# Gated linear attention block: first output tile ahead of the attention product, and another order of the last batch

## The edit

Three parts. In every body after the first, TensorE does the first output tile of the batch before ahead of the attention product. In the last body and behind it, the order of work on TensorE, VectorE, ScalarE and GpSimd is another: VectorE reads the attention result after `q_inverse`, the third and fourth output tiles of batch 14 come after the y product and behind two waits (`centred_ready`, `hhi_ready`), and the last low part of h goes to VectorE. The last batch's normalisation and modulation are two VectorE operations, (y - mean) * scale row, then * rstd + shift row, where there were one on ScalarE and two on VectorE. The transpose of h in the queue waits for one output tile of the batch before that, where it waited for all four.

```diff
@@ -290,8 +292,11 @@
 
             def turn_h(j, t):
                 if j:
-                    sync.wait_ge(out_done, NT * j)
-                sync.wait_ge(hlo_ready, NT * j + t + 1)
+                    sync.wait_ge(out_done, NT * (j - 1) + t + 1)
+                if j == B - 1 and t == NT - 1:
+                    sync.wait_ge(lastlow_ready, 1)
+                else:
+                    sync.wait_ge(hlo_ready, NT * j + t + 1)
                 turn(hT, h_split, t, h_turned[t])
 
             def store(j):
@@ -388,9 +393,19 @@
                 pool.wait_ge(yneg_ready, chains + 1)
                 nc.gpsimd.tensor_tensor(y_off[:, lanes], y_root[:, lanes], y_neg[:, lanes], ALU.mult).then_inc(yrstd_ready, 1)
 
-            def residual(n):
+            def last_rstd_of_y(lanes, count, chains):
+
+                n = lanes.stop - lanes.start
+                pool.wait_ge(ymv_ready, count)
+                nc.gpsimd.tensor_tensor(y_var[:, lanes], y_mv[:, lanes, 1], v_eps.to_broadcast([P, n]), ALU.add).then_inc(yvar_ready, 1)
+                pool.wait_ge(yvar_ready, chains + 1)
+                nc.gpsimd.tensor_tensor(y_root[:, lanes], y_var[:, lanes], half_power[:, lanes], ALU.pow).then_inc(yroot_ready, 1)
+                pool.wait_ge(yroot_ready, chains + 1)
+                nc.gpsimd.tensor_tensor(y_rstd[:, lanes], y_root[:, lanes], x_scale[:, lanes], ALU.mult).then_inc(yrstd_ready, 1)
+
+            def residual(n, tiles=range(NT)):
                 pool.wait_ge(xhat_ready, NT * (n + 1))
-                for t in range(NT):
+                for t in tiles:
                     nc.gpsimd.tensor_tensor(xin[:, n % NX, t, :], xin[:, n % NX, t, :], bo_all[:], ALU.add).then_inc(xres_ready, 1)
 
             rstd_of_x(0)
@@ -443,23 +458,22 @@
                 if i == 1:
                     pool.wait_ge(bias_loaded, 16 * 3)
                     residual(0)
-                elif i == B - 1:
-                    residual(i)
-                q_low(i, 0)
-                if i + 2 < B:
-                    rstd_of_x(i + 2)
-                for t in range(1, NT):
+                for t in range(NT):
                     q_low(i, t)
-                if i < B - 1:
-                    residual(i)
+                    if t == 0 and i + 2 < B:
+                        rstd_of_x(i + 2)
+                    if i == B - 1 and t < 2:
+                        residual(i, (t,))
+                residual(i, range(2, NT) if i == B - 1 else range(NT))
 
             first_body()
             for i in range(1, B):
                 body(i)
-            rstd_of_y(slice(0, 2), NT * (B - 1) + 2, B - 1)
-            rstd_of_y(slice(2, 4), NT * (B - 1) + 4, B)
-            for t in range(NT):
-                h_low(B - 1, t)
+            last_rstd_of_y(slice(0, 2), NT * (B - 1) + 2, B - 1)
+            h_low(B - 1, 0)
+            last_rstd_of_y(slice(2, 4), NT * (B - 1) + 4, B)
+            h_low(B - 1, 1)
+            h_low(B - 1, 2)
 
         @block.scalar
         def _(act):
@@ -527,9 +541,7 @@
             weight_hi("q", wq_raw, wq_hi)
 
             def y_normalise(j, t):
-                if j == B - 1:
-                    act.wait_ge(yrstd_ready, 2 * j + 2 * (t // 2 + 1))
-                elif t == 0:
+                if t == 0:
                     act.wait_ge(yrstd_ready, 2 * j + 2)
                 nc.scalar.activation(yhat[:, t, :], yhat[:, t, :], ACT.Identity, scale=y_rstd[:, t:t + 1],
                                      bias=y_off[:, t:t + 1]).then_inc(yhat_ready, 1)
@@ -638,8 +650,12 @@
                 v_high(i, 3)
                 for t in range(3):
                     q_exp_high(i, t)
-                att_high(i)
-                q_exp_high(i, 3)
+                if i == B - 1:
+                    q_exp_high(i, 3)
+                    att_high(i)
+                else:
+                    att_high(i)
+                    q_exp_high(i, 3)
                 if i + 1 < B:
                     mask_penalty(i + 1)
                 if i + 2 < B:
@@ -650,8 +666,6 @@
             for i in range(1, B):
                 body(i)
             for pair in ((0, 1), (2, 3)):
-                for t in pair:
-                    y_normalise(B - 1, t)
                 for t in pair:
                     half_tanh(B - 1, t)
                 for t in pair:
@@ -911,6 +925,8 @@
                 dve.wait_ge(y_done, NT * i + t + 1)
                 nc.vector.tensor_tensor(yhat[:, t, :].rearrange("p (h d) -> p h d", h=H), HIGH[t][:].rearrange("p (h d) -> p h d", h=H),
                                         q_inv[:, t, :].unsqueeze(2).to_broadcast([P, H, DH]), ALU.mult).then_inc(y_ready, 1)
+
+            def y_statistics(i, t):
                 dve.wait_ge(y_ready, NT * i + t + 1)
                 nc.vector.bn_stats(y_stats[:, t, :], yhat[:, t, :]).then_inc(ystat_ready, 1)
@@ -975,6 +991,7 @@
                 dve.wait_ge(qinv_ready, 1)
                 for t in range(NT):
                     y_out(0, t)
+                    y_statistics(0, t)
                 for t in range(NT):
                     y_moment(0, t)
                 for t in range(NT):
@@ -1033,21 +1050,28 @@
                 q_total(i, 1)
                 k_inverse(i)
                 q_out_max(i, 3)
-                attention_out(i)
-                q_total(i, 2)
-                result(i - 1, 0, LOW)
-                attention_low(i)
                 if more:
+                    attention_out(i)
+                    q_total(i, 2)
+                    result(i - 1, 0, LOW)
+                    attention_low(i)
                     result(i - 1, 1, LOW)
-                q_total(i, 3)
-                q_inverse(i)
-                if more:
+                    q_total(i, 3)
+                    q_inverse(i)
                     result(i - 1, 2, LOW)
                     result(i - 1, 3, LOW)
+                else:
+                    q_total(i, 2)
+                    result(i - 1, 0, LOW)
+                    q_total(i, 3)
+                    q_inverse(i)
+                    attention_out(i)
+                    attention_low(i)
                 dve.wait_ge(qinv_ready, i + 1)
                 if more:
                     for t in range(NT):
                         y_out(i, t)
+                        y_statistics(i, t)
                     for t in range(NT):
                         y_moment(i, t)
@@ -1056,26 +1080,47 @@
                 body(i)
             last = B - 1
 
+            def centred(t):
+                if t == 0:
+                    dve.wait_ge(mod_loaded, 16 * B)
+                dve.wait_ge(ymv_ready, NT * last + t + 1)
+                nc.vector.scalar_tensor_tensor(out=yhat[:, t, :], in0=yhat[:, t, :], scalar=y_mv[:, t, 0:1], in1=mod_all[:, 0, :],
+                                               op0=ALU.subtract, op1=ALU.mult).then_inc(centred_ready, 1)
+
             def modulated(t):
-                scaled(last, t)
-                dve.wait_ge(scaled_ready, NT * last + t + 1)
-                nc.vector.tensor_tensor(yhat[:, t, :], yhat[:, t, :], mod_all[:, 1, :], ALU.add).then_inc(lastmod_ready, 1)
-
-            for pair in ((0, 1), (2, 3)):
-                for t in pair:
-                    y_out(last, t)
-                for t in pair:
-                    y_moment(last, t)
+                dve.wait_ge(centred_ready, t + 1)
+                dve.wait_ge(yrstd_ready, 2 * last + t // 2 + 1)
+                nc.vector.scalar_tensor_tensor(out=yhat[:, t, :], in0=yhat[:, t, :], scalar=y_rstd[:, t:t + 1], in1=mod_all[:, 1, :],
+                                               op0=ALU.mult, op1=ALU.add).then_inc(lastmod_ready, 1)
+
+            def y_taken(t):
+                y_out(last, t)
+                y_statistics(last, t)
+
+            y_taken(0)
+            y_taken(1)
+            y_moment(last, 0)
+            y_moment(last, 1)
+            centred(0)
+            centred(1)
             modulated(0)
             modulated(1)
-            result(last - 1, 1, LOW)
+            y_taken(2)
             silu(last, 0)
             silu(last, 1)
+            y_taken(3)
+            y_moment(last, 2)
+            y_moment(last, 3)
+            centred(2)
+            centred(3)
+            result(last - 1, 1, LOW)
             modulated(2)
             modulated(3)
             result(last - 1, 2, LOW)
             silu(last, 2)
             silu(last, 3)
+            dve.wait_ge(hhi_ready, NT * B)
+            nc.vector.tensor_tensor(h_split[:, NT - 1, LO], h[:, NT - 1, :], h_split[:, NT - 1, HI], ALU.subtract).then_inc(lastlow_ready, 1)
             result(last - 1, 3, LOW)
             for t in range(NT):
                 result(last, t, HIGH)
@@ -1272,18 +1317,20 @@
                     v_product(i, t)
                 for t in range(NT):
                     q_product(i, t)
+
+                out_product(i - 1, 0, LOW)
                 attention_products(i)
-                last_body = i == B - 1
-                for t in range(1 if last_body else NT):
```

(13 more changed lines are left out.)

## What the kernel has to compute

```python
xn = _ln(x, ln_w, ln_b)
q = softmax((xn @ Wq + bq).reshape(b, t, h, dh), axis=-1)
k = softmax((xn @ Wk + bk + (1.0 - src_mask) * -1e6).reshape(b, t, h, dh), axis=1)
v = ((xn @ Wv + bv) * src_mask).reshape(b, t, h, dh)
att = einsum('bnhd,bnhl->bhdl', k, v)
y = einsum('bnhd,bhdl->bnhl', q, att).reshape(b, t, d)
scale, shift = split(silu(emb) @ W_emb + b_emb, 2)
hh = _ln(y, ln2_w, ln2_b) * (1.0 + scale) + shift
return x + silu(hh) @ W_out + b_out
```

## Where the time went without the edit

| what | us |
|---|---|
| median of 3 runs | 848.56 (846.68 to 850.09) |
| the profiled execution's own time | 851.19 |
| its span in the profile | 849.4 |
| PE (TensorE matmul) busy | 786.2 (93%) |
| DVE (VectorE) busy | 722.8 (85%) |
| ACT (ScalarE) busy | 530.4 (62%) |
| POOL (GpSimd) busy | 471.6 (56%) |
| mean granted TensorE clock | 0.975 of full speed |

### Profiler output for the unedited kernel

How to read it: one execution, slowest core, us unless ns; L and a number is a source line. 1 busy time by engine, 2 the same in 40 slices (tenths; PEclk the granted TensorE clock), 3 DMA queues, 4 the chain that set the end, 5 groups by cost and what they waited for, 6 DMA issues and landing times.

```text
span 849.4 us, 13613 instructions
## 1 busy us (share of the span) xinstructions
PE 786.2 (93%) x4723; PEld 399.9 (47%) x4723; DVE 722.8 (85%) x1342; ACT 530.4 (62%) x1216; POOL 471.6 (56%) x504
## 2 busy tenths in 40 slices
PE   3779598999999899999999999999999999999976
PEld 1234445545454545545454544545454545555542
DVE  5498898898989889898989889898988899887884
ACT  2155587477575857577576857577576857584652
POOL 2033477565566565665666555655666555655832
PEclk9898799999999999999999999999999999999998
DMA  8932756687667677676658667576657766473635
GB/s 315 283 75 44 196 92 124 158 149 174 126 169 134 135 152 143 161 149 172 119 147 161 141 150 143 161 149 168 121 148 159 139 155 142 113 149 87 125 51 149
DMA packets 296781, 123.76 MB, mean 146 GB/s; under 512 B 272044, under 2 KB 272760, under 8 KB 296712
## 3 DMA queue, kind: packets, MB, share of 16 engines
q1 hardware_dynamic: 294816, 117.28, 62.9%
q10 hardware_dynamic: 1896, 5.61, 1.7%
HBM read 38.90 MB, written 16.84 MB: 66 GB/s over the span
## 4 chain that ended last, share of the span: by engine, by line
PE 71%; DVE 14%; ACT 5%; DMA 4%; issue 3%; SPq 1%; POOL 1%; DVEq 0%; ACTq 0%; POOLq 0%
PE bank L1087 69%; ACT q L578 2%; DMA qT<-kq_split 1%; DVE v_lo L851 1%; DMA h<-in_L_cond_Wk 1%; DVE yhat L858 1%; SPq L236 1%; PE bank L1156 1%; DVE y_stats L915 1%; DVE yhat L912 1%; DVE xh_split L690 1%; DMA xT<-xh_split 1%; DVE kT L833 1%; ACT kq_split L580 1%; DVE q_max L870 1%
## 5 line engine op out<-in xcount | busy, mean ns | idle before, releaser
L1087 PE MATMUL bank<-wo_hi,hT 128*128 128x512 f16 x512 | 157.5, 384 | 5.8 <-DMA hT<-xh_split 5.8
L1087 PE MATMUL bank<-wv_hi,xT 128*128 128x512 f16 x512 | 156.8, 383 | 0.0
L1087 PE MATMUL bank<-wq_hi,xT 128*128 128x512 f16 x512 | 155.4, 379 | 0.0
L578 ACT ACTIVATE q<-q,q_bias 128x64 f32<-128x64 f32 x512 | 128.8, 333 | 24.6 <-DVE q_bias L872 24.2
L1087 PE MATMUL bank<-xT,wk_hi 128*128 128x512 f16 x480 | 142.9, 379 | 0.0
L416 POOL TENSOR_TENSOR kq_split<-q,kq_split 128x512 f16<-128x512 f32 x64 | 74.1, 1158 | 101.9 <-ACT kq_split L580 101.9
L404 POOL TENSOR_TENSOR yhat<-yhat,mod_all 128x512 f32<-128x512 f32 x60 | 88.0, 1477 | 53.5 <-DVE yhat L858 53.5
L412 POOL TENSOR_TENSOR kq_split<-kT,kq_split 128x512 f16<-128x512 f32 x64 | 80.4, 1265 | 61.0 <-ACT kq_split L565 60.8
L408 POOL TENSOR_TENSOR xh_split<-h,xh_split 128x512 f16<-128x512 f32 x64 | 80.1, 1261 | 56.4 <-ACT xh_split L553 56.4
L534 ACT ACTIVATE yhat<-yhat,y_off,y_rstd 128x512 f32<-128x512 f32 x64 | 46.9, 802 | 88.3 <-POOL y_off L389 88.3
L1087 PE MATMUL bank<-wo_lo,hT 128*128 128x512 f16 x256 | 98.2, 384 | 0.0
(11 more groups left out here) (179 smaller groups left out, 1566.2 us busy)
## 6 DMA issues: line engine op xcount, KB each, us to landing
xin<-in_x SPq DMA_DIRECT2D x15, 1024.0 KB, 5.5
out<-xin SPq DMA_DIRECT2D x15, 1024.0 KB, 4.9
mod_all<-mod_rows_scratch SPq DMA_DIRECT2D x16, 512.0 KB, 4.3
mask_raw<-in_mask_BxSx_fk SPq DMA_DIRECT2D x15, 256.0 KB, 5.3
xin<-in_L_cond_W_emb ACTq DMA_DIRECT2D x2, 1024.0 KB, 16.8
xin<-in_x SPq DMA_DIRECT2D x4, 256.0 KB, 3.7
h<-in_L_cond_Wk SPq DMA_DIRECT2D x4, 256.0 KB, 9.2
yhat<-in_L_cond_Wq ACTq DMA_DIRECT2D x1, 1024.0 KB, 12.0
```

The costliest lines, as they stand in the source:

```text
L578: nc.scalar.activation(head, head, ACT.Exp, bias=q_bias[:, t, e:e + 1]).then_inc(qexp_ready, 1)
L1087: last = nc.tensor.matmul(dst, left, right, start=(n == 0), stop=(n == len(pairs) - 1))
```

## Forecast, written ahead of the run

TensorE was taken to bound the middle batches, with one hole per batch before the attention product. 848.56 - 10.8 (holes) - 2.7 (tail) = 835.1, stated as 835.5 us for leftover slivers; range 832.5 to 840 us.

## Timing with the edit

New time over old: 0.993, so faster.

The changed kernel takes 842.84 us (842.16 to 843.51, 6 runs), the kernel before 848.61 us (846.68 to 850.32, 6 runs). The ratio is 0.993, 95% interval 0.9915 to 0.9945: 4.7 to 7.2 us faster, where 13.1 us had been forecast.

A forecast was written before the change was run, and what follows sets the result against it.

The forecast's parts named there:

- What bounds the middle batches: Middle batches: TensorE is the limit, with one hole per batch before the attention product, awaiting the fourth v_lo; 10.8 us in all.
- So I expect no new wait: Middle batches: attention result 2.6 us later less the hole, but 7.8 us of output tiles still precede the y product.
- a new wait as the way to a slower kernel: Middle batches: attention result or hT costs TensorE 0.3 us more than the hole; fifteen batches 4.5 us, 853 us; slower chance 0.02.
- The longest hole: Longest of 12 holes ahead of the attention product, 2.5 us, counted within the 10.8 us nearly all won.
- The last batch: Tail: later y product outweighed by two modulation operations replacing three steps, and moved output tiles; 2.7 us won in all.
- The slow start of the first of the last four products: Tail: first product on last hT took 5.4 us against 2.6 for the next; moved output tiles partly take this over.
- the second pair of tiles is the limit: Tail: after the moved output tiles partly take over the slow-clock start, the second pair limits the rest; 2.7 us in all.

## Afterwards

### Why the direction was right and the size was wrong

**The main cause.** The change closes one wait of TensorE and runs into a second that was right behind it. Before, TensorE stood idle ahead of the attention product, until VectorE had made the fourth low part of v: 0.78 us in most batches and 2.46 us in the first of them, 10.8 us in all between 120 and 765 us. The first output tile, put there, fills this time: 0.2 us is left. But then TensorE reaches the fourth y product earlier, and the transposed fourth q tile (`qT`) arrived there just in time before. It now waits for it in every second batch or so, 8.9 us in all where it was 1.5. With the move alone the kernel got 4.4 us faster (2.8 to 6.0), not 10.8. With the move, the rest of the change and four exponentials fewer on the way to that transpose it got 13.1 us faster; with those four exponentials fewer and no change it stayed where it was (ratio 0.9992), though the fourth qT then landed 0.9 us early.

**What bounds the middle batches** (TensorE, with one hole per batch made by the fourth low part of v): right. The holes vanished when another product was put into them, and came back when it was taken out again: 11.9 us with only the last batch's part of the change kept. The Trainium skill, page Perfetto Trace Analysis, section Optimization Strategy, says to look for the gaps of the engine that is to be kept busy and for the semaphore behind each. The trace agrees in part: the gap of 0.78 us stood at one place in nearly every batch, but closing 10.8 us of such gaps was worth 4.4 us.

**"So I expect no new wait": this is the step that failed.** The prediction followed only the result that the change delays, the attention product, up to the y product, and found 7.8 us of other work in between. That was right in its outcome: TensorE does not wait for it in the middle batches. Most of the 7.8 us is taken by the making of the result's low part, though, and 2.7 us were left over (ready at 382.69 us in batch 6 of the changed kernel, read from 385.42). But the y product has two inputs. The other, the transposed q, is not delayed by the change: ScalarE starts the fourth tile's exponentials 42.6 us behind the last result operation of the batch before, in nearly all middle batches of both kernels. Only in body 2 did VectorE wait for the later attention product, 0.8 us, and the fourth qT still landed 0.7 us early there. What changed is when TensorE comes for it. In batch 6 before, the fourth transpose was issued at 388.07 us and landed at 391.11, and the first matmul that reads it was due at 391.13. With no slack there, a TensorE that arrives earlier turns what it gains into a wait. It could be read from the trace before. The prediction did name a new wait as the way to a slower kernel, but one for the attention result or hT, in each batch; neither showed.

**Why every second batch, and not each.** The way from the last result operation of one batch over VectorE, ScalarE, GpSimd and the queue to the fourth qT of the next takes 49.6 to 49.7 us where nothing disturbs it (338.71 to 388.40 us in the changed kernel). A batch in which TensorE waits for nothing takes 46.9 us, and the fourth y product comes 1.8 us behind the result operation of its own batch, so TensorE would like qT after 48.7 us. It waits 0.8 to 0.9 us. The wait falls behind the result operation of its own batch, so the next transposed q, which counts from that operation, finds a TensorE that comes 0.8 us later, and there is no wait. So two batches take 94.7 us, against 95.66 before and 93.8 with no wait: half of what was there. Three waits were longer. In bodies 3 and 4 the transpose took 3.50 and 4.75 us, against a median of 3.1, and TensorE waited 1.27 us each time; in body 12 it waited 1.15 us, as the transpose was issued some 0.4 us later than usual, for a reason that was not traced.

**The first batches.** The longest hole, 2.46 us in body 1, was counted as won. It turned into a wait for qT of 2.72 us in the same body. By the two traces, the way from the start of the first y product, that of batch 0 (95.78 us before, 94.25 after), to the last result operation of body 2 took 101.6 us before and 101.1 after, so 0.5 us was won. The granted clock from 125 to 160 us was 0.95 in both, so it has no part in the difference.

**The last batch** was put at 2.7 us; with that part of the change alone the kernel was 2.0 us faster (1.3 to 2.9 by the interval). The steps held in the main. By the profiles, the span from body 14's last result operation to the end went from 78.45 to 76.3 us. That figure alone proves little: the old order took 76.9 us in the profile of the kernel before with four exponentials fewer, and the new order 76.9 us in that of the changed kernel with the same cut, so the 2.0 us rest on the timed runs. Counted from that operation, the last batch's y product starts 2.2 us later (45.0 us against 42.9), where the prediction had some 3; the first modulated tile is ready 2.1 us earlier (52.0 against 54.1), and the first product on the last batch's hT starts 2.2 us earlier (59.83 against 62.03). The slow start of the first of the last four products is gone as well (granted clock 0.94 from 824 to 830 us, where it was 0.50 from 832 to 838 us before), but the end is set by something else. In the changed kernel these are the starts of the last batch's first three output products, in the timeline of TensorE; the fourth follows at 835.14 us with no wait:

```profile
824.63 0.43 PE L1132 MATMUL bank<-wo_hi,hT 128*128 128x512 f16 x1 [0.25 <-DMA hT<-xh_split]
828.15 0.39 PE L1132 MATMUL bank<-wo_hi,hT 128*128 128x512 f16 x1 [0.71 <-DMA hT<-xh_split]
832.54 0.39 PE L1132 MATMUL bank<-wo_hi,hT 128*128 128x512 f16 x1 [1.63 <-DMA hT<-xh_split]
```

TensorE waits 0.71 us for the second hT and 1.63 us for the third, so a faster first product buys nothing more: the second pair of tiles is the limit, as the prediction said.

**The range** of 832.5 to 840 us rested on nearly all of the 10.8 us being won, and left no room for a second wait that takes half of it. With the chain to qT 1 us shorter the kernel took 836.9 us beside 850.4 for the kernel before, about the gain that was forecast. That the two sizes agree is in part luck: the last batch gave 2.0 us and not 2.7, two batches still waited, and body 1 ran at a higher granted clock (1.00 against 0.95 from 125 to 160 us).

### What to carry to other kernels

Before a hole in the busiest engine is priced, list every wait of that engine behind the hole, those that the change does not touch too, and write down by how much each thing arrives early. The engine gets ahead only until the smallest of these is used up, and what it gains beyond that turns into a new wait; here it was about 0 us for the transposed q and 3.7 us for the attention result (ready at 720.24 us in batch 13 before, read from about 723.9). A wait that ends "just in time" hardly shows in a list of waits, so it must be sought by comparing landing times with the first matmul that reads them. The one sign of it in the list of the kernel before was a single wait of 1.5 us for qT, in the batch whose transpose took 4.67 us.

### What the runs showed of the hardware

The transposes of q, all of one size, 128 x 1,024 elements of float16, took 3.0 to 4.9 us from issue to landing from batch 1 on, with a median of 3.1. In the six traces, 52 of these 360 took more than 3.3 us, and during each of the 52 a packet of an instruction queue was under way (q8 or q14 in the DMA view, program code being loaded). Of the other 308 it was so for 77. No run changed the code loading, so this is a coincidence in time, shown without exception, and not a tested cause. What a late one costs depends on what else gives way. Before, a transpose of 4.67 us made TensorE wait 1.49 us, but the hole of 0.78 us in the next batch was gone, and the interval between result operations grew by only 0.63 us (48.46 against 47.83). With the hole closed and the four exponentials left out, one of 4.79 us made it wait 1.63 us, and the interval grew by 1.7 us (48.61 against 46.9).

In the last batch, two VectorE operations of 64 x 256 elements (the low part of the attention result) took 2.47 us together, where the same two take 0.86 us in the middle batches. This repeated with only the last batch's part of the change kept (2.48 us). Timeline of the changed kernel, VectorE and GpSimd, and TensorE's weight load behind them:

```profile
712.99 0.86 DVE L913 TENSOR_TENSOR att_lo<-att,att_hi 64x256 f16<-64x256 f32 x2
...
806.84 2.66 POOL L409 TENSOR_TENSOR xin<-xin,bo_all 128x512 f32<-128x512 f32 x2
...
807.31 2.47 DVE L913 TENSOR_TENSOR att_lo<-att,att_hi 64x256 f16<-64x256 f32 x2 [0.48 <-ACT att_hi L598]
809.84 0.10 PEld L1132 LDWEIGHTS bank<-att_hi,qT 128*128 128x128 f16 x1 [3.95 <-DVE att_lo L913]
```

GpSimd runs two residual additions from 806.84 to 809.50 us, which the change placed there, and TensorE's y product waits for the slow operations. The Trainium skill, page SBUF — State Buffer, section Who interferes with whom, says that a VectorE operation with two inputs in SBUF contends with a GpSimd instruction that reads SBUF, and that the order of issue decides which of the two is blocked. The trace agrees: these operations read `att` and `att_hi`, both in SBUF, the GpSimd additions began 0.47 us before them, and the operations end at 809.78 us, 0.28 us behind the additions. The six traces together bear it out: each of the 180 such operations beside which GpSimd was quiet took 0.40 to 0.42 us, and each of the 12 beside which it worked took 1.05 to 1.37 us. No run moved the additions alone, so what they cost the kernel is argued and not shown; by the two durations it was up to 1.6 us in the last batch.

The granted clock in the tail is not the same from one profile to the next. The stretch with the first of the last four products was granted 0.50 (1.2 of 2.4 GHz) in the kernel before (832 to 838 us), after TensorE had idled for 5.8 us. With only the last batch's part of the change kept, TensorE was busy for only 4.4 of 8 us from 820 to 828 us, and the stretches from 812 to 845 us all read 1.00, behind idle times of 3.50 us (up to 814.21) and 2.90 us (up to 824.56). The whole change, with the same order of work in the tail and idle times of 3.46 and 2.90 us, read 0.79 from 812 to 818 us and 0.78 from 818 to 824 us. So such a stretch can't be counted on at either clock. This is the row of the kernel before (stretch, its us, busy us and counts of PE, PEld, DVE, ACT and POOL, granted clock, DMA share, GB/s):

```profile
832.00:838.00 6.00, 5.02 (x12) 1.81 (x13) 3.78 (x6) 2.68 (x4) 2.27 (x2) 0.50 0.29 58
```

And these are rows of the kernel with only the last batch's part of the change:

```profile
820.00:828.00 8.00, 4.42 (x20) 1.67 (x18) 7.39 (x13) 2.56 (x4) 3.26 (x6) 1.00 0.13 26
828.00:834.00 6.00, 4.20 (x19) 1.81 (x20) 5.13 (x6) 2.62 (x4) 2.33 (x3) 1.00 0.29 55
834.00:840.00 6.00, 4.42 (x22) 1.85 (x20) 2.40 (x5) 0.00 (x0) 0.00 (x0) 1.00 0.89 247
```
